# A fused cross-attention and expert layer: two fallback blocks behind the main block, or one branch inside it

## The chip, the cores and the metric

The kernel runs on one core of one Trainium2 chip. The time is that of one execution on the device, in microseconds; each figure for a kernel is the median of several executions. For the kernel before there are three: 835.19, 836.93 and 838.36 us, median 836.93 us.

## The reference

One layer on `x` of 64 sequences x 32 tokens x 256 channels, in float32, with a context of 64 x 257 x 256:

```python
x = x + cross_attention(layernorm(x), ctx)   # 16 heads of 16; weights by sparsemax, not softmax
x = x + causal_attention(layernorm(x))       # 16 heads, softmax
x = x + top1_experts(layernorm(x))           # 8 experts of 256x256, the likeliest one times its probability
return x
```

`sparsemax` subtracts a threshold `tau` from each row of scores and clips at zero; `tau` is such that the row sums to 1. The reference finds it by sorting. A kernel can find it by iteration, and needs more iterations for some rows than for others.

## The kernel before

The work is cut into 16 tiles of 128 tokens (4 sequences each, `NG = 16`). `queries` is a first block that computes the layer norm and the queries of all tiles. `fused_layer` is the main block: a pipeline written out by hand, in which every engine has its own list of pieces for the tile that it is at, and in which the cross-attention of one tile runs beside self-attention and experts of earlier ones. It finds `tau` with a fixed, small number of steps and keeps in `miss` how far each row's sum is from 1. At the end TensorE turns the worst of it, VectorE reduces it (line 1700) and writes `flag` (line 1706): 1 if all rows are close enough, 0 if not.

Behind it stand two general programs that are needed only if the flag is 0. `general_cross_attention` computes the cross-attention again with 40 steps for each row, and `attention_and_experts` the rest of the layer. Each is a block of its own (lines 1755 and 1995). In either, each of the five engines loads the flag from SBUF into a register and branches over its part of the program if the flag is 1 (`needed`, lines 1757 and 1997). With the inputs used here it is 1, and both are skipped. Their parts differ in length: in the first, SyncE has a handful of DMA issues and a short loop, ScalarE one short loop, GpSimd one instruction in a loop, TensorE and VectorE a loop with four sequences written out. In the second SyncE has 13 DMA issues and a short loop; the other engines have a pipeline of which ten steps are written out and two stand in a loop.

A block (`nc.Block()`) begins every engine's part at the same point and ends with a barrier: every engine executes a DRAIN, which waits until its own work is done, and increments a semaphore; GpSimd waits for all of them and then releases all. In the profile the barrier has the line at which its block begins: 464 for the main block, 1755 and 1995 for the two others.

What each engine does last in the main block: TensorE the last pair of experts (`experts(END, 3)`), ScalarE `keep_gates(END)`, GpSimd a root of the last tile, VectorE `combine(END, 7)` and then a wait for the flag, SyncE the store of the last tile (line 518) and a wait until all stores have landed (lines 546 and 547).

In the profile an engine's name with a q behind it (SPq, DVEq, PEldq) is its sequencer, which executes waits, register work and branches itself and passes the rest on to the engine.

Of the kernel before, what the change touches and what calls it, by code (L numbers as in the profile page):

```python
# [14 lines left out]
ALU = mybir.AluOpType  # L15
# [272 lines left out]
def build(nc, a, out):  # L288
    with ExitStack() as kernel_ctx:
# [4 lines left out]
        flag = keep("flag", [1, 1], I32)  # L294
        with ExitStack() as ctx:
# [70 lines left out]
def fused_layer(nc, a, x_sb, ident, quad_mask, miss, flag, wk, wv, wo, q_bd, q_dram, u_sb, ctx_sb, ctx_in, bd_in, done, out):  # L366
# [5 lines left out]
    with ExitStack() as ctx:  # L372
        sb = lambda name, shape, dt=F32: ctx.enter_context(nc.sbuf_tensor(name, shape, dt))
        sem = lambda name: ctx.enter_context(nc.semaphore(name))
# [84 lines left out]
        dve_total, stored = sem("dve_total"), [sem("stored0"), sem("stored1")]  # L459
        e_made, e_emptied = sem("e_made"), sem("e_emptied")  # L460
        masks_made, attend_made, attend_kept = sem("masks_made"), sem("attend_made"), sem("attend_kept")
        ok_made, least_made, flag_turned, flag_made = sem("ok_made"), sem("least_made"), sem("flag_turned"), sem("flag_made")

        with nc.Block() as block:
            @block.sync
            def _(sp):
# [83 lines left out]
            def _(pool):  # L550
# [83 lines left out]
                root_of_second(END)  # L634

            @block.tensor
            def _(pe):
# [363 lines left out]
                experts(END, 3)  # L1001

            @block.scalar
            def _(act):
# [258 lines left out]
                keep_gates(END)  # L1263

            @block.vector
            def _(dve):
# [443 lines left out]
                dve.wait_ge(flag_made, 2)  # L1710

# [4 lines left out]
def general_cross_attention(nc, a, x_sb, ident, quad_mask, flag, wk, wv, wo, bk, q_dram, vl_dram, row):  # L1716
# [5 lines left out]
    with ExitStack() as ctx:  # L1722
        sb = lambda name, shape, dt=F32: ctx.enter_context(nc.sbuf_tensor(name, shape, dt))
        sem = lambda name: ctx.enter_context(nc.semaphore(name))
# [30 lines left out]
        with nc.Block() as block:  # L1755
            def needed(e):
                return e.If(e.value_load(flag[0:1, 0:1], min_val=0, max_val=1) < 1)

            @block.sync
            def _(sp):  # L1760
                with needed(sp):
                    for c in range(NC):
                        sp.dma_start(q_t[:, c, :].rearrange("p (g n) -> p g n", g=NG),
                                     q_dram[:, :, c * G:(c + 1) * G].rearrange("p g r q -> p g (r q)")).then_inc(q_in, 16)
                    sp.dma_start(x_sb[:, :, :], a["x"]).then_inc(row_in, 16)
                    with sp.Fori(0, NG) as g:
                        sp.wait_ge(v_made, g * G)
                        sp.dma_start(ctx_sb[:, :, :, :], a["ctx_t"][bass.ds(g, 1)].rearrange("o p b c l -> (o p) b c l")
                                     ).then_inc(loaded, 16)
                        sp.wait_ge(o_made, g * G)  # L1770
                        with nc.allow_non_contiguous_dma(reason="one row of 1 KiB for each quad"):
                            sp.dma_start(vl[:, :, :], vl_dram[bass.ds(g * G, G)].rearrange("b t n -> t b n")
                                         ).then_inc(vl_loaded, 16)
                sp.nop()

            @block.gpsimd
            def _(pool):
                with needed(pool):
                    pool.wait_ge(q_in, NC * 16)
                    with pool.Fori(0, B) as n:  # L1780
                        pool.wait_ge(s_made, n)
                        qv = q_t[:, :, bass.ds(n * LQ, LQ)].unsqueeze(2).to_broadcast([P, NC, T, LQ])
                        mv = quad_mask[:, :].unsqueeze(1).unsqueeze(3).to_broadcast([P, NC, T, LQ])
                        nc.gpsimd.tensor_tensor(q_bd[:, :, :].rearrange("p c (j q) -> p c j q", j=T), qv, mv, ALU.mult
                                                ).then_inc(bd_made, 1)
                pool.nop()

            @block.tensor
            def _(pe):
                with needed(pe):  # L1790
                    with pe.Fori(0, NG) as g:
                        pe.wait_ge(loaded, g * 16 + 16)
                        pe.wait_ge(vl_loaded, g * 16 + 16)
                        for b in range(G):
                            n = g * G + b
                            pe.wait_ge(v_kept, n)
                            for m in range(NC):
                                for c in range(NC):
                                    mm = nc.tensor.matmul(kv_ps[:, m, 0:LK], wk[:, c, m * P:(m + 1) * P], ctx_sb[:, b, c, :],
                                                          start=(c == 0), stop=(c == NC - 1))  # L1800
# [713 lines left out]
```

## Time and profile before

| | |
|---|---|
| runs, median (lowest to highest) | 836.93 us (835.19 to 838.36) |
| the profiled execution | 837.28 us |
| its span, first to last instruction | 835.4 us |
| TensorE busy | 727.1 us (87%) |
| VectorE busy | 682.2 us (82%) |
| ScalarE busy | 597.3 us (72%) |
| GpSimd busy | 105.0 us (13%) |
| mean granted TensorE clock | 0.962 |

Span and busy time come from one profiled execution. A busy time counts the instructions that an engine executes; register, branch and semaphore instructions don't count, so a stretch with only these shows as empty. Where a line's own rows are asked for, these instructions are listed too, with their durations in ns (shortest/median/longest) and the time of the first and the last.

### The profile page before, as it was taken

The page shows a single profiled execution, that of the slowest core. Times are in us where ns is not written, and L with a number is a line of the kernel's source. Part 1 is how long each engine was busy: PE and PEld are TensorE (multiplying, and loading weights), DVE is VectorE, ACT ScalarE, POOL GpSimd, SP SyncE. Part 2 cuts the span into 40 slices and gives each one's busy share as a digit, 9 for nine tenths or more (in the row PEclk, how much of TensorE's full clock was granted, in tenths as well). Part 3 has the DMA queues.
Part 4 walks back from the last instruction along what each step waited for, and adds up shares of the span by engine and source line. Part 5 has one row for each costly group of instructions (what it writes and reads, how often), then busy time and mean ns, then how long its engine had stood idle before and what let it go on. Part 6 is the DMA issues. An engine that isn't in the chain of part 4 may idle for free.

```text
span 835.4 us, 22145 instructions
## 1 busy us (share of the span) xinstructions
PE 727.1 (87%) x7295; PEld 521.4 (62%) x7295; DVE 682.2 (82%) x3005; ACT 597.3 (72%) x2015; POOL 105.0 (13%) x365
## 2 busy tenths in 40 slices
PE   2979666879799999999999999999999777788883
PEld 1546455667677777777776767676777555565541
DVE  5439999998969999999999999999999997232542
ACT  1444879888778888888888797979797858852410
POOL 1000010011102020202011111111111113110100
PEclk9999998999999999999999999999999989988987
DMA  7305310202020202030303030302010100000000
GB/s 258 101 27 150 123 58 4 64 9 65 14 64 12 75 12 74 10 76 11 76 10 76 9 77 10 76 11 75 10 21 9 20 9 13 15 2 7 1 13 11
DMA packets 73900, 36.79 MB, mean 44 GB/s; under 512 B 67305, under 2 KB 69746, under 8 KB 71602
## 3 DMA queue, kind: packets, MB, share of 16 engines
q1 hardware_dynamic: 72336, 34.09, 15.5%
q8 instruction: 62, 1.02, 0.5%
q10 hardware_dynamic: 1442, 1.19, 0.4%
q14 instruction: 60, 0.49, 0.2%
HBM read 25.55 MB, written 4.46 MB: 36 GB/s over the span
## 4 chain that ended last, share of the span: by engine, by line
PE 50%; DVE 30%; ACT 7%; issue 3%; SPq 2%; DMA 0%; POOL 0%; DVEq 0%; ACTq 0%
DVE junk_v L1354 15%; PE expert_ps L877 7%; PE quad_ps L661 7%; PE quad_ps L675 6%; PE quad_ps L719 4%; PE z_ps L792 3%; PE z_ps L771 3%; DVE top L1308 3%; PE quad_ps L877 2%; PE o_ps L732 2%; PE quad_ps L698 2%; PE z_ps L753 2%; PE z_ps L820 1%; ACT s_sb L1080 1%; PE z_ps L747 1%
## 5 line engine op out<-in xcount | busy, mean ns | idle before, releaser
L1354 DVE SCALAR_TENSOR_TENSOR junk_v<-s_sb,tau 128x257 bf16<-128x257 f32 x512 | 221.6, 481 | 1.1
L1080 ACT ACTIVATE s_sb<-s_sb,neg 128x257 f32<-128x257 f32 x256 | 133.1, 534 | 4.3 <-POOL neg L559 4.1
L1072 ACT ACTIVATE junk_a<-s_sb,neg 128x257 bf16<-128x257 f32 x256 | 128.4, 504 | 5.4 <-DVE neg L1388 5.4
L661 PE MATMUL quad_ps<-ctx_sb,wk 128*128 128x257 f32 x448 | 112.3, 395 | 6.8 <-ACT s_sb L1029 6.8
L1308 DVE MAX8 top<-s_sb 128x8 f32<-128x257 f32 x256 | 96.4, 413 | 19.9 <-ACT s_sb L1029 19.9
L1354 DVE SCALAR_TENSOR_TENSOR junk_v<-s_sb,low 128x257 bf16<-128x257 f32 x256 | 109.6, 483 | 0.6
L661 PEld LDWEIGHTS quad_ps<-ctx_sb,wk 128*128 128x128 f32 x448 | 85.2, 201 | 19.4 <-ACT s_sb L1029 6.9
L877 PE MATMUL expert_ps<-f_w_exp,f_xt 128*128 128x512 f32 x192 | 95.7, 621 | 0.0
L675 PE MATMUL quad_ps<-wv,ctx_sb 128*128 128x256 f32 x352 | 87.7, 392 | 0.6 <-ACT a_t L1037 0.6
L1037 ACT ACTIVATE a_t<-quad_ps 128x512 f32<-128x512 f32 x128 | 69.9, 602 | 18.2 <-PE quad_ps L719 17.8
L719 PE MATMUL quad_ps<-ident,s_sb 128*128 128x128 f32 x512 | 71.5, 286 | 13.0 <-issue 6.4
L1029 ACT ACTIVATE s_sb<-quad_ps 128x516 f32<-128x516 f32 x128 | 70.0, 606 | 15.6 <-PE quad_ps L698 15.1
L719 PEld LDWEIGHTS quad_ps<-ident,s_sb 128*128 128x128 f32 x512 | 61.1, 147 | 27.0 <-issue 15.6
L675 PEld LDWEIGHTS quad_ps<-wv,ctx_sb 128*128 128x128 f32 x352 | 63.2, 189 | 11.5 <-issue 0.8
L1080 ACT ACTIVATION_READ_ACCUMULATOR s_sb<-s_sb,neg 128x1 f32 x256 | 57.3, 224 | 0.0
L877 PEld LDWEIGHTS expert_ps<-f_w_exp,f_xt 128*128 128x128 f32 x192 | 32.6, 189 | 36.3 <-issue 31.4
L698 PE MATMUL quad_ps<-k_t,q_bd 32*64 32x258 f32 x1024 | 44.6, 404 | 9.0 <-ACT k_t L1013 6.1
L1013 ACT ACTIVATE k_t<-quad_ps 128x257 f32<-128x257 f32 x112 | 42.8, 392 | 11.6 <-PE quad_ps L661 11.3
L1072 ACT ACTIVATION_READ_ACCUMULATOR junk_a<-s_sb,neg 128x1 f32 x256 | 49.7, 194 | 0.0
L1530 DVE SCALAR_TENSOR_TENSOR f_acc<-expert_ps,f_gate,f_acc 128x256 f32<-128x256 f32 x84 | 39.7, 473 | 11.4 <-PE expert_ps L877 11.2
L577 POOL TENSOR_TENSOR f_var<-f_mv,f_eps 128x1 f32<-128x1 f32 x32 | 6.2, 194 | 319.8 <-DVE f_mv L1444 182.6
L732 PE MATMUL o_ps<-a_t,v_sb 128*32 128x64 f32 x2048 | 41.9, 222 | 0.0
(191 smaller groups left out, 1304.9 us busy)
## 6 DMA issues: line engine op xcount, KB each, us to landing
ctx_sb<-in_ctx_t SPq DMA_DIRECT2D x16, 1028.0 KB, 5.2
x_sb<-in_x SPq DMA_DIRECT2D x4, 512.0 KB, 5.6
queries<-q_t SPq DMA_DIRECT2D x4, 512.0 KB, 3.1
q_bd<-queries SPq DMA_DIRECT2D x128, 16.0 KB, 1.8
f_w_exp<-in_w_exp SPq DMA_DIRECT2D x1, 2048.0 KB
al_wide<-al_t SPq DMA_DIRECT2D x128, 1.0 KB
out_x<-f_acc SPq DMA_DIRECT2D x16, 128.0 KB, 4.2
f_bd<-f_q SPq DMA_DIRECT2D x112, 16.0 KB, 1.9
```

The costliest lines, as they stand in the source:

```text
L661: mm = nc.tensor.matmul(key_bank(g, m)[:, 0:LK], wk[:, c, m * P:(m + 1) * P], ctx_sb[:, g % 2, b, c, :], start=(c == 0), stop=(c == NC - 1))
L675: mm = nc.tensor.matmul(value_bank(g)[:, j * D:(j + 1) * D], ctx_sb[:, g % 2, b, c, j * P:(j + 1) * P], wv[:, c, :], start=(c == 0), stop= ...
L698: mm = nc.tensor.matmul(a_ps[64 * c:64 * c + 64, t, 0:W], q_bd[h, g % 2, c * G + b, :], k_t[h, b % 2, c, :], start=True, stop=True)
L719: mm = nc.tensor.transpose(a_ps[:, j, t * P:(t + 1) * P], s_sb[:, g % 3, b, t, j * P:(j + 1) * P], ident[:, :])
L732: mm = nc.tensor.matmul(o_ps[32 * t:32 * t + 32, c * 2 * LQ:(c + 1) * 2 * LQ], v_sb[:, g % 3, b, j, at:at + 32], a_t[:, b % 2, j, t * P + ...
L877: mm = nc.tensor.matmul(expert_ps[expert_bank(g, p)], xt2[:, g % 2, c, :], w_exp[:, c, p * 512:(p + 1) * 512], start=(c == 0), stop=(c == ...
L1029: nc.scalar.activation(s_sb[:, g % 3, b, 2 * pair:2 * pair + 2, :], a_ps[:, 2 * pair:2 * pair + 2, 0:W], ACT.Copy, bias=SHIFT).then_inc(s_ ...
L1037: nc.scalar.activation(a_t[:, b % 2, j, :], a_ps[:, j, :], ACT.Copy).then_inc(turn_kept, 1)
L1072: nc.scalar.activation(junk_a[:, r % JUNK, :], s_sb[:, g % 3, r // T, r % T, 0:LK], ACT.Relu, bias=neg4[:, g % 2, r:r + 1], accum_out=f4[: ...
L1080: ins = nc.scalar.activation(row, row, ACT.Relu, bias=neg5[:, g % 2, r:r + 1], accum_out=weight_sum[:, g % 2, r:r + 1])
L1308: ins = v.max(top[:, r, :], s_sb[:, g % 3, r // T, r % T, 0:LK])
L1354: newton.post(v.scalar_tensor_tensor(junk_v[:, r % JUNK, :], row, t[:, 0, r:r + 1], row, ALU.is_gt, ALU.mult, accum_out=total[:, 0, r:r + 1]))
```

## The change

The two general programs are no longer blocks. Each function now returns five functions, one for each engine, and the main block calls both, one behind the other, inside one branch at the end of each engine's part. Their bodies are as before, but for the indentation and for what follows.

- Each engine first waits for the flag (`flag_made` at 2), loads it and branches, behind its own last work in the main block. SyncE does so behind its last store's issue and ahead of the waits for the stores.
- In the branch, each engine first waits for its part of the main block to be over. All five then meet at the semaphore `ended`, and SyncE clears the semaphores that the second general program shares with the main block (52 of them, the list `shared`). `crossed` is the same meeting between the two general programs.
- The general programs' tensors and semaphores are allocated before `queries` and the main block. The tensors are in scopes that are closed before those of the main block are opened.

```diff
@@ build
+        named = lambda name: kernel_ctx.enter_context(nc.semaphore(name))
+        shared = []
+
+        def shared_with_fused(name):
+            shared.append(named(name))
+            return shared[-1]
...
+            crossed = named("crossed")
+            cross = general_cross_attention(nc, a, x_sb, ident, quad_mask, named, crossed, wk, wv, wo, bk, q_dram, vl_dram, row)
+            rest = attention_and_experts(nc, a, x_sb, ident, quad_mask, shared_with_fused, out)
             done = queries(nc, a, x_sb, ident, quad_mask, wk, wv, wo, bk, q_bd, q_dram, vl_dram, u_sb, row, ctx_sb, ctx_in, bd_in)
-            fused_layer(nc, a, x_sb, ident, quad_mask, miss, flag, wk, wv, wo, q_bd, q_dram, u_sb, ctx_sb, ctx_in, bd_in, done, out)
-            general_cross_attention(nc, a, x_sb, ident, quad_mask, flag, wk, wv, wo, bk, q_dram, vl_dram, row)
-        attention_and_experts(nc, a, x_sb, ident, quad_mask, flag, out)
+            fused_layer(nc, a, x_sb, ident, quad_mask, miss, flag, wk, wv, wo, q_bd, q_dram, u_sb, ctx_sb, ctx_in, bd_in, done, cross, rest, shared, out)
@@ fused_layer
-        sem = lambda name: ctx.enter_context(nc.semaphore(name))
+        own = lambda name: ctx.enter_context(nc.semaphore(name))
+        unused = iter(shared)
+
+        def sem(name):
+            return next(unused, None) or own(name)
...
-        dve_total, stored = sem("dve_total"), [sem("stored0"), sem("stored1")]
+        dve_total, stored = sem("dve_total"), [own("stored0"), own("stored1")]
...
+        ended = own("ended")
+
+        def needed(e):
+            return e.If(e.value_load(flag[0:1, 0:1], min_val=0, max_val=1) < 1)
@@ fused_layer, SyncE
                 for g in (END - 2, END - 1, END):
                     store(g)
+                sp.wait_ge(flag_made, 2)
+                with needed(sp):
+                    sp.wait_ge(stored[0], NG // 2 * 16)
+                    sp.wait_ge(stored[1], NG // 2 * 16)
+                    sp.sem_inc(ended, 1)
+                    sp.wait_ge(ended, 5)
+                    for semaphore in shared:
+                        sp.sem_clear(semaphore)
+                    sp.sem_inc(ended, 1)
+                    cross[0](sp)
+                    rest[0](sp)
                 sp.wait_ge(stored[0], NG // 2 * 16)
                 sp.wait_ge(stored[1], NG // 2 * 16)
@@ fused_layer, TensorE (GpSimd, ScalarE and VectorE likewise, with waits of their own)
                 experts(END, 3)
+                pe.wait_ge(flag_made, 2)
+                with needed(pe):
+                    pe.wait_ge(e_emptied, NG * 4)
+                    pe.wait_ge(dve_bank_emptied, len(DVE_USES))
+                    pe.sem_inc(ended, 1)
+                    pe.wait_ge(ended, 6)
+                    cross[2](pe)
+                    rest[2](pe)
+                pe.nop()
```

## Rows read from the trace of the kernel before

**Rows 1.** Us; busy (x count) of PE, PEld, DVE, ACT, POOL; clock, DMA share, GB/s

```profile
0.00:822.60 822.60, 727.06 (x7295) 521.41 (x7295) 682.20 (x3005) 597.34 (x2015) 105.04 (x365) 0.97 0.17 44
822.60:824.75 2.15, 0.00 (x0) 0.00 (x0) 0.00 (x0) 0.00 (x0) 0.00 (x0) 1.00 0.18 61
824.75:830.00 5.25, 0.00 (x0) 0.00 (x0) 0.00 (x0) 0.00 (x0) 0.00 (x0) 0.66 0.02 6
830.00:835.40 5.40, 0.00 (x0) 0.00 (x0) 0.00 (x0) 0.00 (x0) 0.00 (x0) 0.50 0.06 14
```

**Rows 2.** End of the chain of waits (start, us, what)

```profile
822.08 0.48 DVE f_acc L1530
```

**Rows 3.** Flag, store, its wait, by line (ns min/median/max, first and last start)

```profile
L1706 DVE CAST flag<-least_all x1: 133/133/133, 819.9 to 819.9; 1x1 int32<-1x1 f32 x1
...
L518 SPq DMA_DIRECT2D out_x<-f_acc x16: 332/390/432, 278.4 to 822.6; - x16
...
L547 SPq EVENT_SEMAPHORE  x1: 17/17/17, 824.3 to 824.3; - x1
```

**Rows 4.** SyncE's own waits, from 700 us

```profile
SPq L1995 <- PEq L1995: 4.6, 1, 4.6
SPq L1755 <- PEq L1755: 4.2, 1, 4.2
SPq L547 <- DMA out_x<-f_acc: 1.4, 1, 1.4
```

**Rows 5.** Line 1757, the first block's flag load and branch

```profile
L1757 DVEq TENSOR_LOAD <-flag x1: 546/546/546, 824.8 to 824.8; - x1
...
L1757 ACTq COMPARE_BRANCH  x1: 50/50/50, 825.6 to 825.6; - x1
...
L1757 SPq COMPARE_BRANCH  x1: 50/50/50, 825.7 to 825.7; - x1
...
L1757 DVEq COMPARE_BRANCH  x1: 67/67/67, 825.7 to 825.7; - x1
L1757 PEldq COMPARE_BRANCH  x1: 3900/3900/3900, 825.8 to 825.8; - x1
```

**Rows 6.** Line 1755, the first block's closing

```profile
L1755 ACTq DRAIN  x1: 14/14/14, 825.7 to 825.7; - x1
...
L1755 SPq DRAIN  x1: 7/7/7, 825.8 to 825.8; - x1
L1755 DVEq DRAIN  x1: 81/81/81, 828.6 to 828.6; - x1
L1755 PEldq DRAIN  x1: 74/74/74, 829.8 to 829.8; - x1
```

**Rows 7.** Line 1997, the second block's branch

```profile
L1997 ACTq COMPARE_BRANCH  x1: 45/45/45, 830.6 to 830.6; - x1
...
L1997 DVEq COMPARE_BRANCH  x1: 63/63/63, 830.7 to 830.7; - x1
...
L1997 PEldq COMPARE_BRANCH  x1: 4280/4280/4280, 830.8 to 830.8; - x1
```

**Rows 8.** Line 1995, the second block's closing

```profile
L1995 ACTq DRAIN  x1: 72/72/72, 834.2 to 834.2; - x1
L1995 DVEq DRAIN  x1: 46/46/46, 834.3 to 834.3; - x1
L1995 PEldq DRAIN  x1: 55/55/55, 835.2 to 835.2; - x1
```

**Rows 9.** Line 464, the main block's closing

```profile
L464 PEldq DRAIN  x1: 3827/3827/3827, 817.7 to 817.7; - x1
L464 DVEq COMPARE_BRANCH  x1: 47/47/47, 822.1 to 822.1; - x1
...
L464 SPq DRAIN  x1: 7/7/7, 824.6 to 824.6; - x1
```

**Rows 10.** The page's costliest group

```profile
L1354 DVE SCALAR_TENSOR_TENSOR junk_v<-s_sb,tau 128x257 bf16<-128x257 f32 x512 | 221.6, 481 | 1.1
```

More of the change, by code:

```diff
@@ L634, in _ @@
                 root_of_second(END)
+                pool.wait_ge(flag_made, 2)
+                with needed(pool):
+                    pool.wait_ge(root2_made, NG)
+                    pool.wait_ge(checked, 3 * NG)
+                    pool.sem_inc(ended, 1)
+                    pool.wait_ge(ended, 6)
+                    cross[1](pool)
+                    rest[1](pool)
+                pool.nop()
             @block.tensor
@@ L1263, in _ @@
                 keep_gates(END)
+                act.wait_ge(flag_made, 2)
+                with needed(act):
+                    act.wait_ge(act_bank_emptied, len(ACT_USES))
+                    act.wait_ge(attend_kept, NG - FREE_ATTEND)
+                    act.sem_inc(ended, 1)
+                    act.wait_ge(ended, 6)
+                    cross[3](act)
+                    rest[3](act)
+                act.nop()
             @block.vector
@@ L1710, in _, with general_cross_attention @@
                 dve.wait_ge(flag_made, 2)
+                with needed(dve):
+                    dve.wait_ge(e_emptied, NG * 4)
+                    dve.wait_ge(dve_bank_emptied, len(DVE_USES))
+                    dve.sem_inc(ended, 1)
+                    dve.wait_ge(ended, 6)
+                    cross[4](dve)
+                    rest[4](dve)
+                dve.nop()
         for semaphore in done:
             nc.release_semaphore(semaphore)
-def general_cross_attention(nc, a, x_sb, ident, quad_mask, flag, wk, wv, wo, bk, q_dram, vl_dram, row):
+def general_cross_attention(nc, a, x_sb, ident, quad_mask, sem, crossed, wk, wv, wo, bk, q_dram, vl_dram, row):
     with ExitStack() as ctx:
         sb = lambda name, shape, dt=F32: ctx.enter_context(nc.sbuf_tensor(name, shape, dt))
-        sem = lambda name: ctx.enter_context(nc.semaphore(name))
         ps = lambda name, shape: ctx.enter_context(nc.psum_tensor(name, shape, F32))
@@ L1917, in attention_and_experts, with general_sync @@
-def attention_and_experts(nc, a, x_sb, ident, quad_mask, flag, out):
+        def general_sync(sp):
+            for c in range(NC):
+                sp.dma_start(q_t[:, c, :].rearrange("p (g n) -> p g n", g=NG),
+                             q_dram[:, :, c * G:(c + 1) * G].rearrange("p g r q -> p g (r q)")).then_inc(q_in, 16)
+            sp.dma_start(x_sb[:, :, :], a["x"]).then_inc(row_in, 16)
+            with sp.Fori(0, NG) as g:
+                sp.wait_ge(v_made, g * G)
+                sp.dma_start(ctx_sb[:, :, :, :], a["ctx_t"][bass.ds(g, 1)].rearrange("o p b c l -> (o p) b c l")
+                             ).then_inc(loaded, 16)
+                sp.wait_ge(o_made, g * G)
+                with nc.allow_non_contiguous_dma(reason="one row of 1 KiB for each quad"):
+                    sp.dma_start(vl[:, :, :], vl_dram[bass.ds(g * G, G)].rearrange("b t n -> t b n")
+                                 ).then_inc(vl_loaded, 16)
+            sp.sem_inc(crossed, 1)
+            sp.wait_ge(crossed, 5)
@@ new lines, in general_gpsimd @@
+        def general_gpsimd(pool):
+            pool.wait_ge(q_in, NC * 16)
+            with pool.Fori(0, B) as n:
+                pool.wait_ge(s_made, n)
+                qv = q_t[:, :, bass.ds(n * LQ, LQ)].unsqueeze(2).to_broadcast([P, NC, T, LQ])
+                mv = quad_mask[:, :].unsqueeze(1).unsqueeze(3).to_broadcast([P, NC, T, LQ])
+                nc.gpsimd.tensor_tensor(q_bd[:, :, :].rearrange("p c (j q) -> p c j q", j=T), qv, mv, ALU.mult
+                                        ).then_inc(bd_made, 1)
+            pool.wait_ge(bd_made, B)
+            pool.sem_inc(crossed, 1)
+            pool.wait_ge(crossed, 5)
@@ new lines, in general_sync, with store @@
+        def general_sync(sp):
+            for name, view in later.items():
+                sp.dma_start(view[:], a[name]).then_inc(later_in, 16)
+            sp.dma_start(w_exp[:, :, :], a["w_exp"]).then_inc(e_in, 16)
+            def store(g, par):
+                sp.wait_ge(e_taken, g * 4 + 4)
+                sp.dma_start(out[:, bass.ds(g, 1), :].rearrange("p o d -> p (o d)"), acc[:, par, :]).then_inc(stored[par], 16)
+            with sp.Fori(0, NG // 2) as i:
+                store(i * 2, 0)
+                store(i * 2 + 1, 1)
+            sp.wait_ge(stored[0], NG // 2 * 16)
+            sp.wait_ge(stored[1], NG // 2 * 16)
```

1089 lines of the change are left out of this document (516 added, 573 removed).

## The prediction

> **What bounds the kernel now.** I read the windows first, to see where engines work and where they don't [rows 1]. Up to 822.60 us the engines are busy (TensorE 727 us, VectorE 682 us). From 822.60 us to the end of the span at 835.4 us no engine has a single busy instruction. These 12.8 us are 1.5% of the span, and the change edits almost only them.
>
> The chain of waits ends with VectorE's last addition to the last tile's output, which starts at 822.08 and takes 0.48 us [rows 2]. Its store is issued at 822.6 [rows 3]. What follows is no computation, so the chain has nothing to say of it; SyncE's waits do [rows 4]. SyncE waits 1.4 us for the store to land, then 4.2 us for TensorE's sequencer at the end of the second block (line 1755) and 4.6 us for the same sequencer at the end of the third (line 1995). So the tail is bound by something TensorE's sequencer does twice. The lines of these blocks show what. Each engine loads the flag from SBUF into a register, does some register work, and branches over a body that is not needed. The instruction behind the branch is the block's closing DRAIN. On TensorE the first branch lies at 825.8 and the DRAIN at 829.8 [rows 5, 6], the second at 830.8 and 835.2 [rows 7, 8]: 4.0 and 4.4 us. On VectorE it is 825.7 to 828.6 (2.9 us) and 830.7 to 834.3 (3.6 us). ScalarE jumps over its short first body in 0.1 us (825.6 to 825.7) and over its long second one in 3.6 us (830.6 to 834.2) [rows 5 to 8]. SyncE takes 0.1 us over its first (825.7 to 825.8) [rows 5, 6].
>
> So a jump has two prices here: 0.1 to 0.2 us where the target is near, and 2.9 to 4.4 us where it is far. I read the second as the fetch of instructions that weren't at hand. The Trainium skill ("Runtime: NRT & Kernel Launch", section "Instruction fetch mechanics") says that instructions are prefetched in sequence only, and that a taken branch to outside the two-page window must first fetch its target. The trace agrees in having two prices, 0.1 and 3.6 us on one and the same engine; by that rule a longer body can turn a near jump into a far one, which is the second rival below.
>
> **The change, part by part.**
>
> 1. *Two blocks go.* Each ends in a barrier of all engines, so the two far jumps add up: the first block takes from 824.75 to 830.0, the second from there to 835.4 [rows 1]. In the new kernel each engine takes one flag load and one far jump, and there is one closing barrier, the main block's. Removed from the end of the path: 10.7 us. What comes back is one jump for each engine, started at that engine's own time.
>
> 2. *When each engine jumps, and when it is done.* The flag is written at 819.9, for 0.13 us [rows 3]: no engine can load it before 820.1. The old first block gives the time from load to branch: 824.8 to 825.7 on VectorE, 0.9 us [rows 5]; the others I take alike. Behind the last DRAIN the final barrier needs about 0.3 us (835.2 to the end of the span at 835.4, with rounding) [rows 8].
>  - VectorE: its old branch out of the main block is at 822.1, right after its last instruction has begun and before that ends [rows 2, 9]. So its sequencer is free at 822.1. Load 822.1, branch 823.0, then 2.9 to 3.6 us for the far jump: DRAIN at 825.9 to 826.6. With 0.3 us for the barrier the end is 826.2 to 826.9. If the load has to wait for the engine to finish (822.6), both are 0.5 us later, 826.7 to 827.4.
>  - TensorE: its old DRAIN was waiting at 817.7 with 3827 ns to go [rows 9], so its sequencer is ahead of its work, and stands at the flag's wait at 820.1. Load 820.1, branch 821.0, jump 4.0 to 4.4 us: DRAIN at 825.0 to 825.4, end 825.3 to 825.7. The bound on the other side: if the load waits for the last matmul (821.5, which is 817.7 and 3.8 [rows 9]), the end is 826.7 to 827.1. I take the early one, by VectorE's row, where the sequencer ran ahead.
>  - ScalarE and GpSimd have had no work since before the flag: load 820.1, branch 821.0, and even with 3.6 us for a far jump 824.6. Off the path.
>  - SyncE: its last store is issued at 822.6 for 0.33 us [rows 3], so load 822.9, branch 823.8. If near (0.1 to 0.2 us), it then finds the store landed at 824.3 and is through at about 824.6, as now [rows 3, 9]. If far (2.9 to 3.6 us), 826.7 to 827.4, and the end is 827.0 to 827.7.
>  The store's 1.7 us (822.6 to 824.3 [rows 3]) lies under VectorE's jump and costs nothing either way; before, nothing of the flag work lay beside it. That overlap is a second source of the gain, beside the second jump that is gone.
>
> 3. *SyncE's body grows.* It now holds 52 semaphore clears (one for each name in the list `shared`), both programs' DMA issues and their loops: by my count of the code some 120 instructions, against some 20 to 35 in either old block; over the first it jumped near. None of them runs, and only the jump's length counts. I take it as near but give the far case a chance of its own. ScalarE's and GpSimd's bodies grow too; their jumps are off the path even at 3.6 us.
>
> 4. *The new waits on the flag* in front of the branches. On every engine they stand behind its last work, so what is queued behind them is only the end of the block. Cost: none beyond point 2.
>
> 5. *Semaphores and names.* The main block takes 52 of its semaphores from the shared list, and `crossed` and `ended` are only touched in the body that is skipped. The clears of the first block's semaphores at the start of the main block stay. Tensors of the general programs are now allocated ahead of the main block's, but inside a scope that is closed again before those are allocated, so I expect the same addresses. Zero, bounded by the third rival.
>
> The sum: the last of the ends is VectorE's, 826.2 to 826.9, middle 826.6. Against 835.4 that is 8.8 us less. The profiled execution took 837.28 us, its span and 1.85 us around it; so 828.5 us. That execution lies 0.35 us above the median of the runs, 836.93 us; against the median it is 828.1. I say 828.2 us, 1.0% less.
>
> **The rivals.**
>
> *Two waits late.* The load waits for the engine (VectorE's upper case, TensorE's other bound), or the far jumps slow each other because five engines now fetch within 3 us and beside the last store. For it: the second jump, which three engines missed at once, cost VectorE 3.6 and TensorE 4.4 us, the first, which two missed, 2.9 and 4.0. Going from two to five I allow another 1 us: end 827.1 to 828.4, time 829 to 830.
>
> *SyncE's joined body makes its jump far.* For it: ScalarE, near over the first body and far over the second, shows that length decides. Against it: 120 instructions is little against the hundreds in TensorE's and VectorE's bodies. It gives 827.0 to 827.7 by the sum above, time 828.7 to 829.4. By the window that the same section of the Trainium skill gives (32 KB or 512 instructions on most engines, in two halves), a body of 120 instructions would mostly be near, by my estimate from that figure; no row shows where in the window SyncE stands.
>
> *Slower: the main block's tensors or semaphores move.* If the earlier allocation shifts the tensors in SBUF or PSUM, or new semaphore numbers make waits dearer, the price is paid over 820 us of work. The place is VectorE's 512 refinements of 481 ns in line 1354 [rows 10] and the chain through them. Its point: 8.8 us over these 512 is 17 ns each, 4% of one; above that, the kernel is slower. At 25 ns it would be 12.8 us, less 8.8: 841 us. Against it: the scope closes first, and nothing in the code of the main loop changes.
>
> *The gain is mostly eaten.* A far jump over both bodies costs as much as both single ones did (about 8 us on TensorE), because the distance is walked. TensorE's branch at 821.0 would end at 829.4, the end 829.7, time 831.3; only walking clearly slower than that comes near no change. Against it: TensorE's second body is many times its first, and its jump was only 0.4 us longer.
>
> **How the numbers follow.** Forecast (end near 826.6, time 827.5 to 828.9) 0.52; late loads or crowded fetches 0.17; SyncE far 0.16; gain mostly eaten 0.08, half of which stays within 0.5%; slower 0.03; the rest, 0.04, is an end at 825.5 or earlier (TensorE and VectorE both fast), time about 827. What a measurement of this kernel can tell from no change is about 0.5%, 4.2 us. The medians of runs scatter too: the three of before lie between 835.19 and 838.36. The range from 826.4 to 831.0 us holds the first three and the early case. Faster by more than 0.5% 0.92, within 0.5% 0.05, slower 0.03.
>
> **What would show it.** In the profile of the changed kernel the last VectorE addition still starts near 822.1 and the last store near 822.6 (step 5: main block untouched). There is one flag load for each engine, at about 820.1 on TensorE, ScalarE and GpSimd, 822.1 on VectorE, 822.9 on SyncE (step 2). VectorE's DRAIN comes near 826.3 and is the last; a last DRAIN of TensorE near 826.8 says that its load waited for the matmuls; one of SyncE near 827 says step 3 missed. The span ends 0.3 us later. A main block that ends more than 1 us from 822.6 would make the prediction wrong in a place that it doesn't cover.

## The result, and the profile after

In the first comparison the changed kernel took 825.99 us (median of 4 runs, 824.57 to 827.99) against 836.23 us before (4 runs, 835.19 to 838.36): a ratio of 0.9876, interval 0.9846 to 0.9906. It is faster, as forecast, and by 2.2 us more than forecast: 825.99 us lies outside the range, 0.4 us below its low end. The kernel was timed twice more, in other comparisons: 828.16 us (ratio 0.9911, 0.9884 to 0.9938) and 826.59 us (0.9912, 0.9890 to 0.9934). All runs of before together (39, not all on one chip) have the median 835.53 us and the mean 835.90 us, all of the changed kernel (16) the median 826.98 us and the mean 827.44 us: 8.5 us less.

The profiled execution took 826.36 us, its span is 824.57 us. The windows, with the columns of [rows 1]: the stretch without a busy instruction has shrunk from 12.8 to 3.8 us, and the busy stretch ahead of it ends 1.8 us earlier.

```profile
0.00:820.76 820.76, 726.68 (x7295) 520.66 (x7295) 682.11 (x3005) 597.37 (x2015) 104.28 (x365) 0.97 0.17 45
820.76:824.57 3.81, 0.00 (x0) 0.00 (x0) 0.00 (x0) 0.00 (x0) 0.00 (x0) 0.95 0.14 45
```

The chain of waits ends with the same addition as in [rows 2], 1.83 us earlier:

```profile
820.25 0.48 DVE f_acc L1584
```

The rows of the flag's load and branch (line 478, in place of 1757 and 1997; count: ns min/median/max, first and last start). Each stands once, where [rows 5] and [rows 7] had two of each:

```profile
L478 PEldq TENSOR_LOAD <-flag x1: 488/488/488, 818.3 to 818.3; - x1
...
L478 ACTq COMPARE_BRANCH  x1: 50/50/50, 819.0 to 819.0; - x1
...
L478 POOLq COMPARE_BRANCH  x1: 45/45/45, 819.1 to 819.1; - x1
L478 PEldq COMPARE_BRANCH  x1: 3633/3633/3633, 819.1 to 819.1; - x1
L478 DVEq TENSOR_LOAD <-flag x1: 541/541/541, 820.3 to 820.3; - x1
...
L478 DVEq COMPARE_BRANCH  x1: 77/77/77, 821.2 to 821.2; - x1
...
L478 SPq COMPARE_BRANCH  x1: 50/50/50, 822.0 to 822.0; - x1
```

The main block's closing (line 480), the only one left, in place of [rows 6], [rows 8] and [rows 9]:

```profile
L480 POOLq DRAIN  x1: 101/101/101, 819.5 to 819.5; - x1
L480 ACTq DRAIN  x1: 72/72/72, 822.0 to 822.0; - x1
...
L480 SPq DRAIN  x1: 13/13/13, 822.8 to 822.8; - x1
L480 PEldq DRAIN  x1: 74/74/74, 822.8 to 822.8; - x1
L480 DVEq DRAIN  x1: 59/59/59, 824.3 to 824.3; - x1
```

And SyncE's own waits at the end, which answer to [rows 4]:

```profile
SPq L480 <- PEq L480: 1.7, 1, 1.7
SPq L574 <- DMA out_x<-f_acc: 0.5, 1, 0.5
```

Here is a trap in reading. The wait names TensorE's sequencer (PEq) as the releaser, as it did before, when TensorE was the last. By the DRAINs it has long ceased to be: TensorE's stands at 822.8, VectorE's at 824.3. VectorE now ends the kernel: its load goes out 0.01 us after its last addition has begun, its branch is at 821.2, and the instruction behind it comes 3.1 us later.

### The profile page after: what moved, and what is told of

Same layout as the page of the kernel before. It is cut to its first block, busy times and chain, and to the rows that moved or that the text cites. A ratio compares the mean times of both kernels' runs of the same rounds, so it can differ in the third digit from the quotient of the medians.

```text
span 824.6 us, 22102 instructions
## 1 busy us (share of the span) xinstructions
PE 726.7 (88%) x7295; PEld 520.7 (63%) x7295; DVE 682.1 (83%) x3005; ACT 597.4 (72%) x2015; POOL 104.3 (13%) x365
## 4 chain that ended last, share of the span: by engine, by line
PE 53%; DVE 28%; ACT 7%; issue 3%; SPq 2%; DMA 0%; POOL 0%; DVEq 0%; ACTq 0%
DVE junk_v L1408 14%; PE expert_ps L913 8%; PE quad_ps L697 7%; PE quad_ps L711 7%; PE quad_ps L755 4%; PE z_ps L828 3%; PE z_ps L807 3%; PE quad_ps L913 2%; PE o_ps L768 2%; DVE top L1362 2%; PE quad_ps L734 2%; PE z_ps L789 2%; PE z_ps L856 2%; ACT s_sb L1125 1%; PE z_ps L783 1%
## 5 line engine op out<-in xcount | busy, mean ns | idle before, releaser
L697 PE MATMUL quad_ps<-ctx_sb,wk 128*128 128x257 f32 x448 | 114.1, 400 | 6.8 <-ACT s_sb L1074 6.8
L755 PE MATMUL quad_ps<-ident,s_sb 128*128 128x128 f32 x512 | 69.1, 279 | 13.4 <-issue 6.4
L755 PEld LDWEIGHTS quad_ps<-ident,s_sb 128*128 128x128 f32 x512 | 59.1, 144 | 27.3 <-issue 16.4
L768 PEld LDWEIGHTS o_ps<-a_t,v_sb 128*32 128x32 f32 x2048 | 31.6, 110 | 16.8 <-issue 14.7
```

What stands on the lines that cost most here:

```text
L697: mm = nc.tensor.matmul(key_bank(g, m)[:, 0:LK], wk[:, c, m * P:(m + 1) * P], ctx_sb[:, g % 2, b, c, :], start=(c == 0), stop=(c == NC - 1))
L755: mm = nc.tensor.transpose(a_ps[:, j, t * P:(t + 1) * P], s_sb[:, g % 3, b, t, j * P:(j + 1) * P], ident[:, :])
L768: mm = nc.tensor.matmul(o_ps[32 * t:32 * t + 32, c * 2 * LQ:(c + 1) * 2 * LQ], v_sb[:, g % 3, b, j, at:at + 32], a_t[:, b % 2, j, t * P + ...
```

## How the runs are compared

The whole effect lies behind the main block, so I measure it there: the *tail* is the time from the start of VectorE's last addition to the end of the span. It is the same quantity in all kernels, and the table gives it with the start of each engine's last DRAIN, all in us from that addition's start. (In the kernel before and in "one block" the DRAIN is that of the last block.)

| kernel | last addition starts | tail | VectorE | TensorE | SyncE | ScalarE |
|---|---|---|---|---|---|---|
| before | 822.08 | 13.35 | 12.25 | 13.07 | 8.74 | 12.07 |
| changed | 820.25 | 4.33 | 4.04 | 2.59 | 2.55 | 1.73 |
| changed, again | 820.14 | 4.10 | 3.82 | 2.91 | 2.86 | 1.32 |
| changed, third time | 819.41 | 4.05 | 3.77 | 2.65 | 2.56 | 1.72 |
| one block | 824.46 | 8.32 | 7.23 | 8.02 | 4.07 | 6.44 |
| no general programs | 820.49 | 2.69 | 0.23 | -4.34 | 2.47 | -4.77 |
| two branches | 820.72 | 8.26 | 7.99 | 7.85 | 3.33 | 2.82 |
| VectorE's body out | 819.85 | 2.95 | 1.14 | 2.65 | 2.61 | 1.65 |
| SyncE's body long | 820.56 | 4.84 | 3.77 | 2.73 | 4.62 | 1.38 |
| early branch | 820.58 | 4.07 | 0.01 | 0.20 | 3.85 | -1.18 |
| early branch, timed | 821.89 | 2.76 | 0.01 | 2.39 | 2.53 | -1.54 |
| early branch, SyncE too | 821.46 | 2.82 | 0.01 | 2.52 | 2.49 | -1.56 |

The first column scatters by up to 5 us among kernels with one and the same main block (all but the last three rows). The tail repeats within 0.3 us (4.33, 4.10, 4.05). So where a few us or less are in question, the tail tells more than the time.

## The experiments

**The changed kernel again, twice.** No edit. Are the 2.2 us of the first comparison that go beyond the forecast an effect of the change, or scatter?

> The changed kernel once more, unchanged, beside the kernel before. From the start of VectorE's last addition to the end of the span the profiles show 13.35 us before and 4.31 us after, 9.0 us less. Theory A (the tail is all; what the medians show beyond it is scatter of the main block, through how long the granted TensorE clock stood at its lower level): the ratio comes nearer 0.9892 (9.0 us), and the profiled main block ends anywhere between 819 and 824 us, while the tail is again 4.1 to 4.6 us. Theory B (the change also shortened the main block by 1 to 2 us): the ratio stays at or under 0.9876, and the last addition starts near 820.2 us again.

> The changed kernel for the third time, beside the two others on one chip. Theory A: ratio to before 0.987 to 0.992, tail 4.1 to 4.6 us, 1.1 to 1.5 us over the two kernels with an early branch.

Measured: 828.16 us (6 runs, 826.03 to 830.53) against 836.11 us before (11 runs, 833.52 to 838.76), 8.0 us less; and 826.59 us (6 runs, 825.25 to 830.25) against 834.74 us (11 runs, 832.75 to 837.72), 8.2 us less. The first comparison had shown 10.2 us less. The tails are 4.10 and 4.05 us. The ratios speak for scatter. The place of the last addition doesn't decide: at 820.14 and 819.41 it came early again in both traces, as the other theory had it.

The last addition moves from trace to trace, and the clock moves with it. These are windows of before, with the columns of [rows 1] (the third figure from the right is the granted clock of TensorE; below 1.00 the clock stood at its lower level, 1.2 GHz, for a part of the stretch):

```profile
225.00:245.00 20.00, 18.16 (x189) 13.56 (x188) 13.07 (x59) 16.73 (x59) 1.16 (x6) 0.91 0.27 69
660.00:680.00 20.00, 14.03 (x175) 9.66 (x175) 18.55 (x85) 11.74 (x42) 2.25 (x10) 0.83 0.09 18
690.00:712.00 22.00, 17.33 (x203) 13.11 (x202) 15.16 (x56) 18.17 (x66) 6.42 (x19) 1.00 0.06 13
```

The same windows in the first trace of the changed kernel:

```profile
225.00:245.00 20.00, 17.69 (x194) 13.00 (x193) 14.87 (x68) 18.07 (x65) 1.17 (x6) 1.00 0.30 73
660.00:680.00 20.00, 13.61 (x175) 9.08 (x173) 19.01 (x91) 13.67 (x49) 1.51 (x6) 0.91 0.08 13
690.00:712.00 22.00, 17.32 (x199) 13.53 (x199) 13.26 (x47) 16.48 (x59) 5.07 (x17) 0.92 0.05 11
```

The stretches at the lower level lie elsewhere, though none of the instructions there was edited. In the third trace of the changed kernel 225 to 245 us is at 0.91 again, as before the change, and its last addition comes earliest of all, at 819.41. So a slow stretch in one place doesn't say where the block ends; I have only the coincidence, and which way the clock and the shift act on each other stays open.

**One block behind the main block.** Both programs under one branch, but in a block of their own.

```diff
-                sp.wait_ge(flag_made, 2)
-                with needed(sp): ...              # and likewise on the other four engines
+        with nc.Block() as block:
+            @block.sync
+            def _(sp):
+                with needed(sp): ...              # and likewise on the other four engines
```

> Half of the change: both general programs behind one branch, but in a block of its own behind the main block's barrier, so one far jump and one barrier are gone and nothing lies beside the last store or the last additions. Theory A (two sources, 5.3 us for the second jump with its block and 3.7 us for the overlap): the tail after the start of the last addition is 13.35 less 5.3, about 8.0 us (7.5 to 8.5), ratio about 0.9937. Rival (the far jump over both bodies costs what both single ones did): 11 to 12 us, ratio 0.998. Rival (overlap is worth nothing, the store's landing is the limit): tail as in the changed kernel, 4.3 us.

Measured: 830.06 us (ratio 0.9926, 0.9901 to 0.9951), tail 8.32 us. The branches (line 478) and the closing of the added block (line 1728):

```profile
L478 SPq COMPARE_BRANCH  x1: 50/50/50, 828.0 to 828.0; - x1
...
L478 DVEq COMPARE_BRANCH  x1: 67/67/67, 828.1 to 828.1; - x1
L478 PEldq COMPARE_BRANCH  x1: 4310/4310/4310, 828.1 to 828.1; - x1
...
L1728 SPq DRAIN  x1: 56/56/56, 828.5 to 828.5; - x1
...
L1728 DVEq DRAIN  x1: 81/81/81, 831.7 to 831.7; - x1
L1728 PEldq DRAIN  x1: 73/73/73, 832.5 to 832.5; - x1
```

The five loads stand at 827.1 to 827.3, behind the barrier and the store; then all jump together, and the dearest jump, TensorE's, sets the end. That divides the gain in two: 13.35 to 8.32, or 5.0 us, is the second jump with its block; 8.32 to the 4.16 us that the three traces of the changed kernel have on average, or 4.2 us, comes from each engine jumping at its own time. By the times the two parts are 6.05 and 1.90 us in the same comparison; but this kernel's profiled main block ended 2.4 us later than before's, and its median is no better a witness for 1 or 2 us than that.

Not all of the 4.2 us need be overlap with the store and the last additions. Here the far jumps of VectorE, TensorE and ScalarE start within 0.2 us of each other, and VectorE's takes 3.6 and TensorE's 4.4 us. In the three traces of the changed kernel, over the same bodies, VectorE starts 2.0 us behind TensorE, and the two take 2.9 to 3.1 and 3.7 to 4.0 us. By the DMA records the 16 KB instruction fetch during TensorE's jump took 1.87 us here and 0.96 to 1.26 us there. So far jumps taken at one moment seem to slow each other. No run varies only that, so it isn't shown.

**No general programs.** All five pieces behind the flag are left out, so that the programs aren't there at all: the bound of what any such edit can give.

```diff
-                pe.wait_ge(flag_made, 2)
-                with needed(pe): ...
-                pe.nop()                          # and likewise on the other four engines
```

> Leaves out both general programs with their flag loads and branches; the flag is still computed. Theory A: the tail is the last store's landing and the closing barrier, 2.5 to 2.9 us after the start of the last addition; so 1.5 us are still to be had behind the changed kernel, ratio to before about 0.987. If Theory B of the first run holds because more or fewer instructions shift the main block, this kernel's main block should end at a third place, more than 2 us from 822.1 and 820.2 us.

Measured: 825.02 us (0.9858, 0.9830 to 0.9887), tail 2.69 us. What remains is SyncE: issue the store, wait for it (1.7 us), close. The changed kernel stands 1.4 to 1.6 us above it.

**Two branches in the main block.** Each engine jumps over either program by itself, without a barrier between them.

```diff
                     cross[2](pe)
+                with needed(pe):
                     rest[2](pe)                   # and likewise on the other four engines
```

> The changed kernel, but each engine branches twice, once over the first general program and once over the second, both in the main block with no barrier between. Theory A (a far jump costs a fetch whatever its length): VectorE pays 3.1 us and 0.6 to 0.9 us for the load and again 2.9 to 3.6 us; tail 4.3 and 3.6 to 4.4, about 8.3 us; TensorE ends at about the same time. So overlap with the last store alone is worth 13.35 less 8.3, some 5 us, and the joined jump 4. Rival (the first jump's fetch brings the second target too, or only bodies of one length are dear): tail 5 to 6 us.

Measured: 830.57 us (0.9940, 0.9920 to 0.9959), tail 8.26 us. Lines 478 and 480 of VectorE and TensorE:

```profile
L478 PEldq COMPARE_BRANCH  x2: 3440/4057/4674, 819.6 to 823.8; - x2
...
L478 DVEq COMPARE_BRANCH  x2: 56/66/77, 821.6 to 825.1; - x2
...
L480 PEldq DRAIN  x1: 13/13/13, 828.6 to 828.6; - x1
L480 DVEq DRAIN  x1: 51/51/51, 828.7 to 828.7; - x1
```

A second load and jump cost 4.1 us with no block and no barrier around them. VectorE's second branch is at 825.1 and its DRAIN at 828.7, 3.6 us, as in the old second block [rows 7, 8]. So of the 5.0 us that the second block had cost, most was its load and jump and not its barrier, and two jumps over one body each are dearer than one over both.

**VectorE's body left out.** VectorE keeps the flag, the branch and the meeting, not the two programs.

```diff
                     dve.wait_ge(ended, 6)
-                    cross[4](dve)
-                    rest[4](dve)
```

> The changed kernel without VectorE's part of the general programs (its branch stays, over a body of only a few waits). Theory A (VectorE's far jump sets the end): VectorE's branch takes 0.1 to 0.5 us, its DRAIN comes by 1.6 us after its last addition's start, and the end falls to where SyncE and TensorE put it, tail 2.7 to 3.0 us. Rival (another engine ends within 0.2 us of VectorE anyway): tail 4.0 us or more.

Measured: 825.62 us (0.9880, 0.9852 to 0.9907), tail 2.95 us. The closing:

```profile
L480 DVEq DRAIN  x1: 17/17/17, 821.0 to 821.0; - x1
...
L480 SPq DRAIN  x1: 13/13/13, 822.5 to 822.5; - x1
L480 PEldq DRAIN  x1: 73/73/73, 822.5 to 822.5; - x1
```

With a near jump VectorE is through at 821.0, TensorE and SyncE are now last together, and the tail is 1.2 us shorter. VectorE's far jump is the end of the changed kernel, and nothing else stands more than 0.3 us above the floor.

**SyncE's body made long.** 400 more instructions in the branch, none of which runs.

```diff
                     rest[0](sp)
+                    for _ in range(400):
+                        sp.sem_clear(shared[0])
```

> The changed kernel with SyncE's skipped body made longer by 400 clears. Theory A (a jump's price has two levels, by whether its target was fetched already): SyncE's jump, 0.5 us in the changed kernel, becomes 2.9 to 3.6 us; its DRAIN comes 4.9 to 5.6 us after the last addition's start, and the tail grows to 5.1 to 6.0 us. Rival (on SyncE length doesn't count): tail 4.3 us, as in the changed kernel.

Measured: 827.43 us (0.9905, 0.9869 to 0.9940), tail 4.84 us. SyncE's rows of lines 478 and 480:

```profile
L478 SPq COMPARE_BRANCH  x1: 50/50/50, 822.4 to 822.4; - x1
...
L480 SPq DRAIN  x1: 13/13/13, 825.2 to 825.2; - x1
```

In the changed kernel these two lie 0.8 us apart, here 2.8 us. SyncE's next instruction, its wait for the store, comes 2.6 us behind the branch instead of 0.5 us (0.5 to 0.8 us in the three traces), and SyncE takes VectorE's place as the last: the rival with SyncE far, built. The tail is 0.7 us longer than the changed kernel's, less than I had expected: SyncE's far jump took 2.6 us, not the 2.9 to 3.6 us taken from VectorE.

**Jumps of eight lengths.** VectorE's part of the branch is replaced by eight branches over 16 to 1024 instructions.

```diff
-                with needed(dve): ...
+                for length in (16, 64, 128, 192, 256, 384, 512, 1024):
+                    with needed(dve):
+                        for _ in range(length):
+                            dve.sem_clear(shared[0])
```

> VectorE's part of the general programs is left out; in its place VectorE branches, behind its last work, over eight bodies of 16, 64, 128, 192, 256, 384, 512 and 1024 instructions, each behind a flag load of its own. Measured is the time from each branch to the next instruction. Theory A (two levels): 0.1 to 0.5 us for the short ones and 2.8 to 3.7 us for the long ones, with no growth from 384 to 1024; the step between 64 and 256. Rival (the distance is walked): the time grows with the length, 1024 at least twice 384.

Measured in one profiled execution (846.54 us, the tail is 21.9 us of jumps). The rows of line 478 of VectorE, all eight in one group:

```profile
L478 DVEq TENSOR_LOAD <-flag x8: 304/308/550, 822.8 to 841.0; - x8
...
L478 DVEq COMPARE_BRANCH  x8: 56/56/77, 823.7 to 841.6; - x8
```

From each branch to the instruction behind it (the next load, and the DRAIN behind the last):

| instructions jumped over | 16 | 64 | 128 | 192 | 256 | 384 | 512 | 1024 |
|---|---|---|---|---|---|---|---|---|
| us | 0.60 | 0.20 | 1.00 | 2.94 | 2.80 | 2.85 | 3.13 | 2.89 |

There are two levels with a step between 128 and 192 instructions: 0.2 to 1.0 us below it, where 0.1 to 0.5 us was expected, and 2.8 to 3.1 us above it. From 192 to 1024 instructions the price doesn't grow: the distance isn't walked.

The trace of before had a price between the prediction's two already, on GpSimd in the second block:

```profile
L1997 POOLq COMPARE_BRANCH  x1: 45/45/45, 830.6 to 830.6; - x1
...
L1995 POOLq DRAIN  x1: 106/106/106, 831.1 to 831.1; - x1
```

That is 0.5 us, where the first block's jumps of ScalarE and SyncE took 0.1 to 0.2 us.

**The flag earlier, VectorE's branch in an idle stretch.** If the far jump can't be made cheap it can be moved to where the engine waits anyway. The flag is made one stage earlier, VectorE branches between two experts of the third-last tile, and the rest of its main block stands in both arms (`finish`).

```diff
+                dve.wait_ge(flag_turned, 1)
+                v.tensor_reduce(least_all[:, :], o_ps[0:1, 0:P], AX.X, ALU.min).then_inc(flag_made, 1)
+                dve.wait_ge(flag_made, 1)
+                v.tensor_copy(flag[:, :], least_all[:, :]).then_inc(flag_made, 1)
                 mask_scores(END - 1)
...
+                fine = dve.value_load(flag[0:1, 0:1], min_val=0, max_val=1)
+                with dve.If(fine < 1):
+                    finish()
                     ...
+                with dve.If(fine > 0):
+                    finish()
```

> The changed kernel, with the flag computed some 55 us earlier (the turn of the worst row right behind the last but two tiles' experts, the minimum and the cast right behind it) and VectorE's branch taken in an idle stretch of 3.7 us in the last tiles, with VectorE's remaining additions written out on both sides of the branch. TensorE's sequencer then branches as soon as it has issued its last matmul. Theory A: VectorE's 4.05 us (load to DRAIN) lie beside its wait for TensorE, the end is set by the last store's landing and SyncE's 0.2 us, tail 2.7 to 3.0 us instead of 4.3; the main block is not later by more than 0.4 us; time 1.0 to 1.5 us under the changed kernel. Rival: the sequencer's stall delays the chain of the last tiles, as the idle stretch is not idle for the sequencer; the last addition comes 1 to 4 us later and eats the gain.

Measured: 826.94 us (0.9892, 0.9864 to 0.9921), tail 4.07 us. VectorE's branch, and the closing:

```profile
L1773 DVEq COMPARE_BRANCH  x1: 77/77/77, 779.8 to 779.8; - x1
...
L480 DVEq DRAIN  x1: 524/524/524, 820.6 to 820.6; - x1
L480 PEldq DRAIN  x1: 73/73/73, 820.8 to 820.8; - x1
...
L480 SPq DRAIN  x1: 13/13/13, 824.4 to 824.4; - x1
```

VectorE is through at once (its DRAIN only waits for the addition), TensorE at 820.8, and the tail is no shorter: SyncE has become the last. The DMA view of this kernel's end says why (engine, operation, count, KB, median us from issue to landing):

```profile
out_x<-f_acc SPq DMA_DIRECT2D x1, 128.0 KB, 3.1
```

In before and in the first trace of the changed kernel the same store landed after 1.7 and 1.8 us. The store is 128 packets of 1 KB. By the trace's DMA records 120 of them are through at 822.44, each in some 47 ns. The other eight come one behind the other from 822.92 on, and five of them take 107 to 133 ns. A 16 KB fetch of instructions, the size that comes beside TensorE's jumps, runs from 821.98 to 822.94. The kept records don't name the DMA engine; but eight packets are one engine's even share of 128 over 16, so I take it that these eight stood behind the fetch on its engine. TensorE's early jump had moved its fetches onto the last store. A smaller case of it is in the second trace of the changed kernel: three slow packets (120 to 188 ns), and the store landed after 2.1 us.

The jump itself costs the last tiles nothing. Behind its branch VectorE's next additions wait as long for TensorE as in the changed kernel, 3.73 us (start, us, what, and in brackets the idle time before it and what ended it):

```profile
783.12 1.00 DVE L1586 SCALAR_TENSOR_TENSOR f_acc<-expert_ps,f_gate,f_acc 128x256 f32<-128x256 f32 x2 [3.73 <-PE expert_ps L913]
```

**The same, with TensorE's flag load held back.** One wait, for the last but one reading of the experts' banks, puts TensorE's jump and its fetches at another time.

```diff
                 pe.wait_ge(flag_made, 2)
+                pe.wait_ge(e_emptied, NG * 4 - 1)
                 with needed(pe):
```

> The early branch with one wait more: TensorE loads the flag only when all but the last of VectorE's 64 pairs of additions are done, some 2 us ahead of the last addition, so that its branch and the fetches behind it come about as late as in the changed kernel. Theory C (in the early branch's run the last store landed after 3.1 instead of 1.7 us because a fetch of TensorE's next instructions, started 2.9 us after its jump landed or so, ran beside it): the store lands after 1.7 to 2.1 us, SyncE's DRAIN comes 2.3 to 2.9 us after the last addition's start, the tail is 2.8 to 3.2 us. Rival (the landing is late because VectorE or ScalarE are earlier, or by chance): landing 2.5 us or more again, tail 3.9 to 4.2 us.

Measured: 825.98 us (5 runs; 0.9888, 0.9868 to 0.9909), tail 2.76 us. The DMA view, and then the closing:

```profile
out_x<-f_acc SPq DMA_DIRECT2D x1, 128.0 KB, 1.7
```

```profile
L480 DVEq DRAIN  x1: 524/524/524, 821.9 to 821.9; - x1
...
L480 PEldq DRAIN  x1: 73/73/73, 824.3 to 824.3; - x1
L480 SPq DRAIN  x1: 13/13/13, 824.4 to 824.4; - x1
```

TensorE's branch (row 478) now stands at 820.8, 1.0 us ahead of the last addition's start where it had been 3.5 us ahead; its jump ends 0.1 us ahead of SyncE's DRAIN, and the store lands in 1.7 us. That the fetch delayed the store rests on these two traces and the packets; in the other eleven traces the last store lands after 1.7 to 2.1 us.

**SyncE's branch early as well.** SyncE jumps ahead of its last store's issue, which then stands in both arms.

```diff
-                for g in (END - 2, END - 1, END):
+                for g in (END - 2, END - 1):
                     store(g)
...
+                fine = sp.value_load(flag[0:1, 0:1], min_val=0, max_val=1)
+                with sp.If(fine < 1):
+                    store(END)
                     ...
+                with sp.If(fine > 0):
+                    store(END)
```

> As the run before, and SyncE branches too before its last work: it loads the flag behind the last store but one, with the last store written out on both sides of the branch. SyncE then has no load and no jump behind the store: its DRAIN comes with the landing, 2.3 to 2.5 us after the last addition's start, and TensorE's jump (DRAIN 2.6 to 3.0 us) ends last; tail 2.8 to 3.2 us, the same within 0.2 us as the run before. If TensorE's jump lands early, the tail is 2.7 us, that of the kernel without general programs.

Measured: 825.68 us (5 runs; 0.9878, 0.9856 to 0.9900), tail 2.82 us. Against the last version, with SyncE as it was, nothing is gained: SyncE's load and near jump already lay under the store. By the tail both of these kernels beat the changed one by 1.3 us and stand 0.1 us above the floor of 2.69 us. By the medians of the same comparison (825.98 and 825.68 against 826.59 us) it is 0.6 and 0.9 us, and the intervals overlap, so the times alone don't settle it.

## Where the prediction held, and the step that failed

- **What bounds the tail: right.** Far jumps, taken twice in a row, each behind a barrier. One trace gives 5.0 us for the second jump with its block, another 4.1 us for a load and a jump alone.
- **Point 1, two blocks go and one jump comes back: right.** The sum was 8.8 us; the tail went from 13.35 to 4.33 us, 9.0 us, and over three traces 9.2 us on average.
- **Point 2, VectorE is the last: right, in each part.** Its sequencer loads while the addition runs. Load to branch 0.9 us as taken; the jump 3.1 us, within 2.9 to 3.6; 0.3 us for the barrier. In the trace with its body left out the tail falls by 1.2 us. Of the rival "two waits late" the first half is out: neither engine's load waited for the engine. The second half, far jumps that slow each other, cost nothing here, but wasn't put to the test either: only three of the five jumps were far, and VectorE's started 2.0 us behind the others'. Where three started within 0.2 us, VectorE's took 3.6 us, in the second block before and in "one block".
- **Point 2, TensorE: early as chosen, a little mis-sized.** Its load stands at 818.3, the first moment that the flag allows, though the engine had matmuls to run. From branch to DRAIN it took 3.7 us (3.7 to 4.0 in the three traces) where I had taken 4.0 to 4.4; the DRAIN came 2.6 us behind the start of the last addition where I had 2.9 to 3.3. It was off the path either way.
- **Point 2, the store hidden: right.** SyncE's DRAIN lies 2.55 us behind that addition; the forecast of 824.6 was 2.5 us behind it.
- **Point 3, SyncE near: right in kind.** Counted in the program, its branch passes about 90 instructions, 52 of them the clears, not some 120. But near was priced at 0.1 to 0.2 us, by the rows of the first block. In "one block", where nothing else is waited for, it took 0.5 us. In the changed kernel SyncE's next instruction also comes 0.5 us later, but there the store's landing ends that time and covers the jump. With 400 instructions more the jump is far, as that rival said, at 2.6 us.
- **The rival that walks the distance is out**: 192 and 1024 instructions cost the same.
- **Point 5, nothing moves: no shift shows.** The tensors' and semaphores' changes leave no mark above the scatter. Take the tail and the 1.8 us around the span off the mean of all runs, and the last addition starts at 820.7 us before and 821.5 us in the changed kernel; that is an estimate, which gives every run the tail of the traces. Bodies left out don't move it either: without the general programs, but with the changed kernel's allocations, it is at 820.49. No run changes the allocations alone.
- **How the numbers follow: this is the step that failed.** It took the end of one profiled main block (last addition 822.08, store 822.6) and the median of three runs as a firm base, and gave the scatter no term of its own; below the forecast it left 1.8 us. The term that was off is the main block's end: the last addition was taken to start at 822.1 and started at 820.25, and the rest of the sum was within 0.2 us. The start of the last addition lies anywhere from 819.4 to 824.5 in kernels whose main block is the same, the profiled one of before at 822.08. Runs of one kernel differ by 6 us (changed: 824.57 to 830.53, standard deviation 1.9 us over 16 runs; before: 1.7 us over 39). A median of four such runs against a median of three is easily 1 or 2 us off. Of the profiled difference, 837.28 less 826.36, or 10.9 us, 9.0 us is tail and 1.8 us is the main block's. The two later comparisons gave 8.0 and 8.2 us, all runs together 8.5 us; 826.98 us, the median of the 16, is 1.2 us below the forecast and inside its range. The base, 836.93 us, was itself 1.4 us above the median of the 39 runs, and the first median of the changed kernel 1.0 us below that of its 16. So a miss of 2.2 us is of the size of the scatter; what moves the main block from run to run stays open. The text had also said that a main block that ended more than 1 us from 822.6 would make it wrong in a place that it doesn't cover; it ended at 820.8.

The two-price reading stands on the trace of before and on the eight lengths. The Trainium skill's rule ("Runtime: NRT & Kernel Launch", section "Instruction fetch mechanics"), that a taken branch to outside the two-page window must fetch the target page, agrees with the step and with the flat price above it. The same section has pages of 16 KiB, 256 instructions, so by an estimate from it two of them would keep a jump over 192 instructions near more often than not. The trace has the step below that. And the page of the changed kernel lists its two instruction queues (packets, MB, share of the DMA engines) with 16 KB a packet in one, 8 KB in the other:

```profile
q8 instruction: 61, 1.00, 0.5%
...
q14 instruction: 58, 0.48, 0.2%
```

While VectorE alone jumps, from 827 us on in the trace with the eight lengths, the DMA records have only 8 KB packets; the 16 KB packets come beside TensorE's jumps. Here the measurement decides over the page's single size.

## What to carry to other kernels

A branch over code that is never run cost about 3 us on VectorE once the body was longer than some 130 to 190 instructions, whatever its length, and 3.4 to 4.8 us on TensorE here: so merge such branches, and let each engine take its own as soon as it is free, ahead of a barrier, beside the last store. If one still ends last, move it into a stretch in which its engine idles, and look at what its fetches then run beside. Before a forecast of 1% leaves out a time 1 or 2 us away, ask how far the untouched part of the kernel moves from run to run.

## What the runs showed of the hardware that I had not expected

- A near jump has no one price: 0.6, 0.2 and 1.0 us over 16, 64 and 128 instructions on VectorE, 0.5 us over about 90 on SyncE ("one block") and 0.5 us on GpSimd in the second block before.
- The second load of the same flag is cheaper than the first: 541 and 326 ns on VectorE, 535 and 289 ns on SyncE, in the kernel with two branches.
- Far jumps that start together are dearer: VectorE 3.6 and TensorE 4.3 to 4.4 us where three engines jumped within 0.2 us, 2.9 to 3.1 and 3.7 to 4.0 us where they were apart. The number of engines alone doesn't explain it: two at once took 2.8 and 4.0 us in the first block before, and 3.6 and 4.8 us in "two branches". The cause is not shown.
- Instruction fetches and data get in each other's way. With a 16 KB fetch beside it the last store landed 1.4 us later (3.1 against 1.7 us), and that ate the gain of a change elsewhere.
- An unedited main block moves by up to 5 us between traces, and the stretches at the lower clock level move with it.
